# Top-two expert weights of the last attention: fetched per sequence instead of weighed over all four, with the keys spread on GpSimd

## What was changed

The gate stage keeps the two softmax shares of each sequence (instead of four gates) and the indices of its two experts. SyncE reads the two indices of each sequence into a register and copies these experts' blocks, 128 x 1536 B each, from `experts` to one of four buffers of `selected`. GpSimd multiplies the pair by its shares and adds the two halves. ScalarE no longer multiplies an expert; it copies the keys with their bias to `kT`, and GpSimd spreads them. VectorE's key step is gone. SyncE sends most of the output stores between the fetches instead of after them.

```diff
-        weighted = st.sb("weighted", [C, 2, 4, 3 * C]) if mixed else None
+        weighted = st.sb("weighted", [C, 2, 2, 3 * C]) if mixed else None
+        selected = st.sb("selected", [C, SEL, 2, 3 * C]) if mixed else None
+        chosen = [st.sem(f"chosen{k}") for k in range(SEL)]
...
                 prefetch(sp, later, arrived)
+                if mixed:
+                    for b in range(B):
+                        if b >= SEL:
+                            sp.wait_ge(mix_first, b - SEL + 1)
+                        for k in range(2):
+                            expert = sp.value_load(mixed[3][b:b + 1, k:k + 1], min_val=0, max_val=3)
+                            sp.dma_start(selected[:, b % SEL, k, :], mixed[2][:, bass.ds(expert, 1), :]).then_inc(chosen[b % SEL], 16)
+                        if last and b >= 12 and (b - 12) % GB == 0:
+                            early.append((b - 12) // GB)
+                            store(sp, early[-1])
...
                 def mix(b):
-                    gate, _, experts = mixed
+                    pool.wait_ge(chosen[b % SEL], 32 * (b // SEL + 1))
+                    shares = mixed[0][:, 2 * b:2 * b + 2].rearrange("p (e a) -> p e a", a=1).broadcast_to([C, 2, 3 * C])
+                    nc.gpsimd.tensor_tensor(weighted[:, b % 2, :, :], selected[:, b % SEL, :, :], shares, ALU.mult).then_inc(mix_first, 1)
+                    pool.wait_ge(mix_first, b + 1)
                     if b >= 2:
                         pool.wait_ge(projected, b - 1)
-                    w = weighted[:, b % 2, :, :]
-                    shares = gate[:, 4 * b + 1:4 * b + 4].rearrange("p (e a) -> p e a", a=1).broadcast_to([C, 3, 3 * C])
-                    nc.gpsimd.tensor_tensor(w[:, 1:4, :], experts[:, 1:4, :], shares, ALU.mult).then_inc(mix_step, 1)
-                    pool.wait_ge(mix_first, b + 1)
-                    pool.wait_ge(mix_step, 3 * b + 1)
-                    nc.gpsimd.tensor_tensor(w[:, 0:2, :], w[:, 0:2, :], w[:, 2:4, :], ALU.add).then_inc(mix_step, 1)
-                    pool.wait_ge(mix_step, 3 * b + 2)
-                    nc.gpsimd.tensor_tensor(wmix[:, b % 2, :], w[:, 0, :], w[:, 1, :], ALU.add).then_inc(mix_step, 1)
+                    nc.gpsimd.tensor_tensor(wmix[:, b % 2, :], weighted[:, b % 2, 0, :], weighted[:, b % 2, 1, :], ALU.add).then_inc(mix_step, 1)
...
                     mix(0)
                     mix(1)
                     mix(2)
-                if spread_on_pool:
-                    spread_keys(0)
+                spread_keys(0)
                 for t in range(B + (5 if closing else 0)):
...
-                    if spread_on_pool and t + 1 < B:
+                    if t + 1 < B:
                         spread_keys(t + 1)
...
-                def mix_one(b):
-
-                    if b >= 2:
-                        act.wait_ge(mix_step, 3 * b - 3)
-                    nc.scalar.activation(weighted[:, b % 2, 0, :], mixed[2][:, 0, :], ACT.Identity, scale=mixed[0][:, 4 * b:4 * b + 1]).then_inc(mix_first, 1)
...
-                def bias_and_spread_keys(b):
-
-                    dve.wait_ge(projected, b + 1)
-                    k_in = core.psum[:, MISC_BANK, K_AT].rearrange("p (a n) -> p a n", a=1).broadcast_to([C, QUAD, nk])
-                    mask = place[:, :].rearrange("p (h a) -> p h a", a=1).broadcast_to([C, QUAD, nk])
-                    nc.vector.scalar_tensor_tensor(out=keys_q[:, b % 2, :, :], in0=k_in, scalar=mixed[1][:, 1, b:b + 1], in1=mask,
-                                                   op0=ALU.add, op1=ALU.mult).then_inc(k_copied, 1)
```

More of the change, by code:

```diff
@@ L588, in build_attention8 @@
     HALF = H // 2
-    spread_on_pool = mixed is None
+    SEL = 4
     closing = close_wo is not None or close_wo_load is not None
@@ L646, in scores, with store @@
             return core.psum[:, S_BANK + 2 * h:S_BANK + 2 * h + 2, 0:QUAD * nk].rearrange("p a (j n) -> p a j n", j=QUAD)
+        early = []
+        def store(sp, n):
+            sp.wait_ge(x_done, GB * (n + 1))
+            sp.dma_start(core.out.rearrange("(n g) t c -> n t g c", g=GB)[n], core.x[:, n * GB:(n + 1) * GB, :]).then_inc(stored, 16)
         with nc.Block() as block:
@@ L655, in _ @@
                 prefetch(sp, later, arrived)
+                if mixed:
[8 more added lines that the diff above has]
+                            store(sp, early[-1])
                 if last:
-                    out = core.out.rearrange("(n g) t c -> n t g c", g=GB)
                     for n in range(NG):
-                        sp.wait_ge(x_done, GB * (n + 1))
-                        sp.dma_start(out[n], core.x[:, n * GB:(n + 1) * GB, :]).then_inc(stored, 16)
+                        if n not in early:
+                            store(sp, n)
                     sp.wait_ge(stored, 16 * NG)
@@ L757, in project @@
                     if mixed is not None:
-                        pe.wait_ge(mix_step, 3 * b + 3)
+                        pe.wait_ge(mix_step, b + 1)
                     if b >= 4:
@@ L776, in score @@
                     pe.wait_ge(q_done, b + 1)
-                    pe.wait_ge(k_done if spread_on_pool else k_copied, b + 1)
+                    pe.wait_ge(k_done, b + 1)
                     if b >= 1:
@@ L887, in _ @@
                 act.wait_ge(consts, n_consts)
-                def mix_one(b):
-                    if b >= 2:
-                        act.wait_ge(mix_step, 3 * b - 3)
-                    nc.scalar.activation(weighted[:, b % 2, 0, :], mixed[2][:, 0, :], ACT.Identity, scale=mixed[0][:, 4 * b:4 * b + 1]).then_inc(mix_first, 1)
                 def copy_qk(b):
                     act.wait_ge(projected, b + 1)
[L897 to L901, removed]
+                    if b >= 2:
+                        act.wait_ge(k_done, b - 1)
+                    k_bias = bk[:, :] if biased else (mixed[1][:, 1, b:b + 1] if mixed else 0.0)
+                    nc.scalar.activation(kT[:, b % 2, :], core.psum[:, MISC_BANK, K_AT], ACT.Identity, bias=k_bias).then_inc(k_copied, 1)
                     q_bias = bq[:, :] if biased else (mixed[1][:, 0, b:b + 1] if mixed else 0.0)
@@ L932, in copy_closed @@
                         nc.scalar.activation(core.xT[:, k - 3, :], core.psum[:, OT_BANK, X_AT], ACT.Identity).then_inc(xT_done, 1)
-                if mixed:
-                    mix_one(0)
-                    mix_one(1)
                 copy_qk(0)
                 copy_v(0)
-                if mixed:
-                    mix_one(2)
                 for t in range(B + (7 if closing else 2)):
@@ L954, in _ @@
                         exponential(t, 0)
-                    if mixed and t + 3 < B:
-                        mix_one(t + 3)
                     if 0 <= t - 1 < B:
@@ L1043, in statistics @@
                     nc.vector.tensor_scalar(ve[:, b % 4:b % 4 + 1], mv[:, b % 4, 1:2], EPS, None, ALU.add).then_inc(ve_done, 1)
-                if not spread_on_pool:
-                    bias_and_spread_keys(0)
                 if value_mean is not None:
@@ L1051, in _ @@
                         softmax_in(t, 0)
-                    if not spread_on_pool and t + 1 < B:
-                        bias_and_spread_keys(t + 1)
                     if t < B:
@@ L1882, in _, with build_gate @@
                         normalise(b)
-def build_gate(core, gate, mixed_bias, residual_bias):
+def build_gate(core, gate, idx, mixed_bias, residual_bias):
     nc, inp = core.nc, core.inp
@@ L1898, in build_gate @@
         top = st.sb("top", [B, 8])
-        idx = st.sb("idx", [B, 8], U32)
         idf = st.sb("idf", [B, 2])
@@ L1909, in build_gate @@
         wT = st.sb("wT", [E4, B])
-        diag = st.sb("diag", [B, B, E4])
+        diag = st.sb("diag", [B, B, 2])
         b_o = st.sb("b_o", [T, C])
@@ L1944, in _ @@
                 pe.wait_ge(step, 15)
-                nc.tensor.matmul(core.psum[:, 3, 0:B * E4], core.ones[0:B, :], diag[:, :, :].rearrange("p b e -> p (b e)"), start=True, stop=True).then_inc(mm, 1)
+                nc.tensor.matmul(core.psum[:, 3, 0:B * 2], core.ones[0:B, :], diag[:, :, :].rearrange("p b e -> p (b e)"), start=True, stop=True).then_inc(mm, 1)
                 pe.wait_ge(step, 16)
@@ L1990, in _ @@
                 dve.wait_ge(step, 14)
-                v.tensor_tensor(diag[:, :, :], core.ident[0:B, 0:B].rearrange("p (b a) -> p b a", a=1).broadcast_to([B, B, E4]),
-                                w[:, :].rearrange("p (a e) -> p a e", a=1).broadcast_to([B, B, E4]), ALU.mult).then_inc(step, 1)
+                v.tensor_tensor(diag[:, :, :], core.ident[0:B, 0:B].rearrange("p (b a) -> p b a", a=1).broadcast_to([B, B, 2]),
+                                sm[:, :].rearrange("p (a e) -> p a e", a=1).broadcast_to([B, B, 2]), ALU.mult).then_inc(step, 1)
                 dve.wait_ge(mm, 3)
@@ L1995, in _ @@
                 dve.wait_ge(mm, 4)
-                v.tensor_copy(gate[:, :], core.psum[:, 3, 0:B * E4]).then_inc(acted, 1)
```

(8 more changed lines are left out.)

## The program it belongs to

```python
pooled = hidden_states.mean(axis=1)
logits = relu(pooled @ Wg1 + bg1) @ Wg2 + bg2
vals, idx = top_k(logits, 2)
sm = softmax(vals, axis=-1)
weights = zeros_like(logits).at[arange(B)[:, None], idx].set(sm)

def moe_proj(W, b):
    Wc = einsum('be,ecd->bcd', weights, W)
    bc = weights @ b
    return einsum('btc,bcd->btd', hidden_states, Wc) + bc[:, None, :]
q, k, v = moe_proj(Wq, bq), moe_proj(Wk, bk), moe_proj(Wv, bv)   # each cut into 16 heads
attn = softmax(einsum('bthd,bshd->bhts', q, k) / sqrt(D), axis=-1)
out = einsum('bhts,bshd->bthd', attn, v).reshape(B, T, C)
return out @ Wo + bo
```

## The kernel as it stood

| what | before |
|---|---|
| runs | 1330.64 us (1327.0 to 1331.75) |
| profiled execution | 1331.19 us, span 1329.4 us |
| busy: PE, DVE, ACT, POOL | 1125.0, 972.6, 867.7, 548.0 us |
| gate stage ends, `ffn1` begins | about 1078 us of the span |
| first scores of `ffn1` | 1089.6 us |
| landing of a 512 KB load (`w_gate`, `w_up`) | 4.3, 7.0 us |
| DMA over the span | 9 GB/s on the mean |

### Its profile

The page is one execution under the profiler, slowest core; times in us unless marked ns, Lnnn a source line. Parts: engine busy times, 40 slices in busy tenths (PEclk is TensorE's granted clock), DMA queues, the critical chain, the costliest instruction groups (busy, mean ns, idle before and its releaser), DMA issues. The chain is left out here.

```text
span 1329.4 us, 27608 instructions
## 1 busy us (share of the span) xinstructions
PE 1125.0 (85%) x10294; PEld 884.6 (67%) x10295; DVE 972.6 (73%) x2348; ACT 867.7 (65%) x1648; POOL 548.0 (41%) x587
## 2 busy tenths in 40 slices
PE   7649999866786599999979999999999628888886
PEld 3337777765335367777768888888888515666664
DVE  5946777543857489999936777777777647999996
ACT  5618888832345577888836666666666416888885
POOL 2967676520027413333320000000000086999994
PEclk9959999976889799999979999999999958999999
DMA  4000000002000200000000000000000000000000
GB/s 107 1 7 2 2 2 2 1 3 48 1 0 1 56 1 1 2 2 2 2 27 1 1 1 1 2 1 1 1 1 1 4 4 1 10 10 9 17 10 17
DMA packets 23254, 12.19 MB, mean 9 GB/s; under 512 B 8906, under 2 KB 22806, under 8 KB 23126
## 3 DMA queue, kind: packets, MB, share of 16 engines
q1 hardware_dynamic: 22550, 10.44, 3.2%
q10 hardware_dynamic: 576, 0.00, 0.0%
HBM read 8.34 MB, written 2.10 MB: 8 GB/s over the span
## 5 line engine op out<-in xcount | busy, mean ns | idle before, releaser
L1612 POOL TENSOR_TENSOR xattn_rstd<-xattn_ve,pow_half 128x1 f32<-128x1 f32 x32 | 17.6, 551 | 341.9 <-DVE xattn_ve L1843 341.9
L1806 DVE TENSOR_REDUCE xattn_negmax<-psum 128x4 f32<-128x308 f32 x128 | 61.3, 479 | 98.4 <-PE psum L1679 98.4
L1747 ACT ACTIVATE xattn_uv<-psum 128x616 f32<-128x616 f32 x124 | 84.8, 684 | 41.4 <-PE psum L1656 41.4
L1752 ACT ACTIVATE xattn_sc<-xattn_sc 128x308 f32<-128x308 f32 x128 | 58.9, 460 | 64.2 <-DVE xattn_sc L1813 60.6
L698 POOL TENSOR_TENSOR xattn_sc<-xattn_sc,xattn_negmax 128x616 f32<-128x616 f32 x64 | 77.8, 1216 | 52.1 <-DVE xattn_negmax L984 52.1
L1656 PE MATMUL psum<-ctxT,xattn_at 96*128 96x154 f32 x512 | 89.6, 297 | 1.5 <-DVE xattn_bt L1855 1.4
L989 DVE TENSOR_REDUCE attn_negmax<-psum 128x8 f32<-128x1024 f32 x64 | 77.8, 1216 | 17.4 <-PE psum L782 17.4
L1679 PE MATMUL psum<-xattn_uv,xT 128*128 128x308 f32 x256 | 87.6, 423 | 0.9 <-DVE xattn_uv L1858 0.9
L1656 PE MATMUL psum<-ctxT,xattn_bt 96*128 96x154 f32 x512 | 87.9, 294 | 0.0
L922 ACT ACTIVATE attn_pT<-psum 128x1024 f32<-128x1024 f32 x64 | 65.3, 1021 | 34.3 <-PE psum L800 34.3
L989 DVE TENSOR_REDUCE ffn_negmax<-psum 128x8 f32<-128x1024 f32 x64 | 78.1, 1220 | 9.0 <-PE psum L782 9.0
(11 more groups left out here) (332 smaller groups left out, 3357.4 us busy)
## 6 DMA issues: line engine op xcount, KB each, us to landing
x<-in_x_dram SPq DMA_DIRECT2D x8, 256.0 KB, 4.9
out_dram<-x SPq DMA_DIRECT2D x8, 256.0 KB, 2.5
front_cin<-in_ctx_dram SPq DMA_DIRECT2D x4, 231.0 KB
w_gate<-in_L_ffn_w_gate_dram SPq DMA_DIRECT2D x1, 512.0 KB, 4.3
w_up<-in_L_ffn_w_fc_dram SPq DMA_DIRECT2D x1, 512.0 KB, 7.0
w_down<-in_L_ffn_w_proj_dram SPq DMA_DIRECT2D x2, 256.0 KB, 6.1
xattn_wq<-in_L_xattn_Wq_dram SPq DMA_DIRECT2D x1, 512.0 KB, 4.1
xattn_wo<-in_L_xattn_Wo_dram SPq DMA_DIRECT2D x1, 512.0 KB, 7.1
```

Of the source, the lines that this page charges most:

```text
L1612: nc.gpsimd.tensor_tensor(rstd[:, b % 2:b % 2 + 1], ve[:, b % 2:b % 2 + 1], core.pow_half[:, 0:1], ALU.pow).then_inc(rstd_done, 1)
L1747: nc.scalar.activation(uv[:, n % 2, :, :, 2 * nk * j:2 * nk * (j + 1)], core.psum[:, bank:bank + 2, 0:WIDE].rearrange("p u (b k) -> p u b ...
L1752: nc.scalar.activation(probabilities(u), probabilities(u), ACT.Exp, scale=scale).then_inc(p_ready, 1)
L1806: nc.vector.tensor_reduce(negmax[:, u % 2, :], scores(u), X_AXIS, ALU.max, negate=True).then_inc(max_step, 1)
```

## On the chip

The edit saved 1.1% of the run time.

The changed kernel takes 1315.22 us as the median of 4 runs (1311.55 to 1317.87), against 1330.38 us of 4 runs before (1327.0 to 1331.75): ratio 0.9888, 95% interval 0.9858 to 0.9918, so 11 to 19 us less. The profiled execution took 1314.81 us with a span of 1313.1 us.

A forecast was written before the change was run, and what follows sets the result against it. The prediction took VectorE to set the last attention's pace: 18 us saved in the steps (6.88 to 6.3 us each), 8 us lost at the start, net -10 us; 1320 us predicted, range 1308 to 1335.

The forecast's parts named there:

- 4.8 us of work: GpSimd in the last attention: weighing 1.41 and 1.00, spread 1.04, rsqrt 0.56, normalisation 0.80 us; below VectorE's 6.22.
- the step at 6.3 us: Last attention, per sequence: VectorE alone 6.22 us, the series chain about 6.4 to the next maximum but one; 6.3 taken.
- 18 were forecast: Steady part of the last attention: 31 x 0.58 = 18 us saved.
- the forecast's mechanism: Last attention: VectorE sets the pace at 6.88 us a sequence; removing its key step frees 0.66 us of each.
- the start: First scores of the last attention: fetches after w_o and three weighings before the first spread, 5 to 11 us later, taken as 8.
- the landing: Start of the last attention: 6 x 196 KB at 512 KB in 4.3 to 7.0 us, 10 to 16 us from about 1081.
- The feared way to slower: SyncE and its queue: index reads and copies take say 7.4 us a sequence, giving 1354 us; slower in all 0.14.

The follow-up runs named there:

- the fetch alone: Changed kernel with the key step back on VectorE, experts still fetched and only two weighed: 1332.00 us, ratio 1.0013 to the kernel before.

## Looking back

### Why the prediction was right, and which term was off

The main cause of the measured gain is VectorE's time. In the last attention VectorE ran without a gap before, 6.88 us a sequence, and the change took a key step (the instruction that adds the bias to the keys and spreads them) out of it that held 0.66 us of that. Putting an unused instruction of that shape back on VectorE, with all else changed, brought the steps from 6.41 and 6.23 us in turn back to 6.88 and the launch from 1315.22 to 1334.49 us. With the fetch and the lighter weighing but the keys spread by VectorE the launch took 1332.0 us, no gain over the 1329.78 us of the kernel before, measured beside it. ScalarE's query copy had waited 47.1 us in all for the key step before; with the unused instruction put back this wait stayed gone, and there was no gain, so ending it was worth nothing by itself.

What GpSimd gave up made the move possible: with the keys on GpSimd but all four experts weighed, most steps took 7.5 to 8.5 us (7.54 where GpSimd had no wait) and the launch 1359.57 us. The forecast said GpSimd would have 4.8 us of work and stay below VectorE; it has 1.47 + 1.00 + 1.04 + 0.56 + 0.80 = 4.87.

The forecast put the step at 6.3 us and not at VectorE's own 6.22, since variance, rsqrt, normalise, weighing, spread and scores follow one another in GpSimd's order and some wait comes back. That held: from the end of the variance to the next sequence's first maximum the chain took 6.36 us, more than 6.22. In one step the variance ended 0.05 us after the first maximum had started, and the step was 6.36 + 0.05 = 6.41 us; the maximum so held up started 0.13 us after the next variance had ended (1207.93 + 0.15 against 1208.21), and that step was 6.36 - 0.13 = 6.23. With the weighing moved ahead of the layer norm, from the second step on all are 6.21 or 6.22.

From the first maximum of the first sequence to that of the last it took 215.87 us before and 196.42 after, 19.5 us less where 18 were forecast. The difference between the fetch with the keys left on VectorE and the whole change, 214.33 - 196.42 = 17.9 us, is the key step. The other 1.5 us are no part of the forecast's mechanism; they lie in the second step of the stage, 8.60 us before and 7.13 with the fetch alone. These are the scores that end it, in the kernel before:

```profile
1106.07 2.09 PE L782 MATMUL psum<-ffn_keys_q,ffn_qT 32*128 32x512 f32 x8 [2.33 <-DVE ffn_sc L996]
```

and with the fetch alone:

```profile
1105.09 1.14 PE L796 MATMUL psum<-ffn_keys_q,ffn_qT 32*128 32x512 f32 x8 [1.81 <-DVE ffn_sc L999]
```

TensorE's granted clock was 0.51 of full speed during the first (its level of 1.2 GHz) and 1.00 during the second (2.4 GHz). Just ahead of them it was 1.00 in both, and TensorE had been idle for 2.33 and 1.81 us. The key step of that stretch had begun 0.5 us later as well, behind projections that took 0.63 us where they took 0.39 with the fetch alone.

The mis-sized term is the start. The forecast had the first scores 8 us later: three weighings stand ahead of the first spread, so six blocks of 192 KB had to land first, in 10 to 16 us by the rate of 512 KB loads from HBM. Counted from the stage's first DMA, the issue of `w_o`, the first maximum came 17.62 - 13.32 = 4.3 us later. The fetches of the changed kernel by their line (ns of the issue, min/median/max), and the start of its timeline:

```profile
L670 SPq DMA_DIRECT2D ffn_selected<-experts x64: 485/494/564, 1079.3 to 1257.3; - x64
...
DMA to landing us min/median/max: 2.1/2.2/3.6
```

```profile
1079.33 12.43 SPq L670 DMA_DIRECT2D ffn_selected<-experts  x11
```

```profile
1082.96 1.47 POOL L701 TENSOR_TENSOR ffn_weighted<-ffn_selected,gate 128x768 f32<-128x768 f32 x1 [3.94 <-DMA ffn_selected<-experts]
...
1087.39 0.37 ACT L906 ACTIVATE ffn_kT<-psum,mixed_bias 128x128 f32<-128x128 f32 x1 [16.89 <-PE psum L779]
...
1087.95 1.47 POOL L701 TENSOR_TENSOR ffn_weighted<-ffn_selected,gate 128x768 f32<-128x768 f32 x1
...
1090.44 1.04 POOL L717 TENSOR_TENSOR ffn_keys_q<-ffn_kT,ffn_place 128x512 f32<-128x512 f32 x1
1091.60 0.55 PEld L794 LDWEIGHTS psum<-ffn_keys_q,ffn_qT 32*128 32x128 f32 x8 [4.63 <-issue]
```

A block copied from SBUF to SBUF lands 2.2 us after its issue, and index read and issue together come every (12.43 - 0.49)/10 = 1.2 us. Five such distances and a landing make 8.2 us for six blocks, an estimate, and all but the first pair landed while GpSimd weighed: it waited 3.94 us for the first pair and not at all for the third (1087.95). Only this first wait is the fetch's, and the shorter weighing pays most of it back: with the fetch but the keys on VectorE the start grew by 14.60 - 13.32 = 1.3 us. The other 3.0 us are nearly all the first spread's place in GpSimd's order: its keys were ready at 1087.39 + 0.37 = 1087.76, and it began at 1090.44, behind the third weighing. The forecast had this place in its sum; what it sized wrong was the landing. No run put that spread ahead of the third weighing.

The Trainium skill, "DMA: Bandwidth & Descriptors", section "Anatomy of one DMA — SWDGE (gpsimd) path", gives for a DMA that GpSimd issues a fixed part of about 2.0 us and 436 GB/s for the rest: an estimate of 2.45 us for 192 KB. These copies go by SyncE's queue; the trace's 2.2 us is near it, and it decides.

The feared way to slower, index reads and copies that take SyncE more than 6.88 us a sequence, did not come: two of each take 2.4 us.

The rest of the stage, behind the last sequence's first maximum, grew by 1.1 us (21.73 to 22.80), which the forecast did not have. It is TensorE's clock in the profiled execution. For 12.2 us the two tails run alike at a granted clock of 1.00; then that of the changed kernel falls to 0.58 (1302.5 to 1304.7) and 0.50 (to its last product), while before it stays at 1.00 to the last product. The output projection of the last sequence but one, before:

```profile
1322.23 0.39 PE L853 MATMUL psum<-ffn_w_o,ffn_o2T 128*128 128x128 f32 x2
```

and in the changed kernel:

```profile
1305.30 0.64 PE L865 MATMUL psum<-ffn_w_o,ffn_o2T 128*128 128x128 f32 x2
```

TensorE had done the same work in both up to the fall (8.8 us busy of the 12.2), so why its clock fell is open. With the unused instruction put back, all else as changed, the clock stayed at 1.00 there and the rest was 21.80 us, so the change does not bring it about each time.

Sum of the stage: +4.3 at the start, -19.5 in the steps, +1.1 at the end, -14.1 us, where +8 and -18 were forecast. The start came 3.7 us cheaper and the steps 1.5 us shorter than forecast, both to the good, and the end took back 1.1; the profiled executions differ by 2 us more ahead of the stage, where nothing shows the change at work. Hence 1315 and not 1320: the mechanism was as forecast, and of what the launch gained beyond it the clock's 1.5 us in the second step and the 2 us from ahead of the stage belong to no term of the forecast.

### What to carry to other kernels

Where one engine runs end to end, the saving is the start-to-start distance that its instruction holds in the steady part, times the steps; what other engines lost, or waited less for, was worth nothing by itself here but made room for the move. Then follow the receiving engine's program order: a moved step behind a late-released one gave part of the gain back here, in steps that alternate, and at the start it waited behind what was queued ahead of it. Put an unused instruction of the same shape back to separate an engine's time from the waits that hung on it.

### What had not been expected

Sixty-four copies of 192 KB inside SBUF, up to 106 GB/s in one of the profile's 40 slices, left the engines' times alone: VectorE's maximum took 1220 ns before and 1219 ns after, its subtraction 1225 and 1224, GpSimd's 384-element sum 1004 and 1003. The Trainium skill, "SBUF — State Buffer", section "SBUF: two separate sides", says that a DMA and a compute operation cannot slow one another there; these rows agree.

A chain only 0.14 us longer than VectorE's own step (6.36 against 6.22) showed as alternating steps, 6.41 and 6.23 us, with a mean of 6.32; the mean alone would have hidden which wait it was.
